# Relative attention: table making moved into the main block, with loads in another order

**Profiler page.** One profiled execution on the slowest core, in us unless ns is written; L12 is line 12 of the kernel. 1 busy time (PEld: TensorE's weight loads), 2 busy tenths in 40 slices (PEclk: granted clock), 3 DMA queues, 4 the chain that ended last, 5 costly groups with the idle time before them and its releaser, 6 DMA issues. The chain is left out here.

```text
span 2689.1 us, 49998 instructions; the slowest of 8 cores (2653.5 to 2689.1 us)
## 1 busy us (share of the span) xinstructions
PE 2169.0 (81%) x17330; PEld 1273.6 (47%) x17330; DVE 1900.3 (71%) x3191; ACT 1747.9 (65%) x3536; POOL 1296.3 (48%) x849
## 2 busy tenths in 40 slices
PE   3888888988988978677777776997888988898856
PEld 1444444444444434444444443665555646464533
DVE  2677777777777855899999998226675758576642
ACT  3888877887888856567676765325665657465612
POOL 4645544544545205688888887103241524233220
PEclk7999999999999999899999999778999999899966
DMA  4999999999999920202020100402222222223200
GB/s 133 320 313 303 308 282 299 314 291 303 302 307 323 312 86 8 41 6 37 2 41 2 25 2 9 123 1 61 64 74 67 69 74 60 76 50 89 58 1 4
DMA packets 196998, 352.29 MB, mean 131 GB/s; under 512 B 25446, under 2 KB 43756, under 8 KB 194988
## 3 DMA queue, kind: packets, MB, share of 16 engines
q1 hardware_dynamic: 195308, 346.40, 43.4%
q10 hardware_dynamic: 1440, 2.70, 0.3%
HBM read 161.84 MB, written 142.87 MB: 113 GB/s over the span
## 5 line engine op out<-in xcount | busy, mean ns | idle before, releaser
L666 POOL TENSOR_TENSOR l1a_prob<-l1a_ex,l1a_rec 128x1024 f32<-128x1024 f32 x256 | 514.9, 2012 | 84.0 <-ACT l1a_rec L623 84.0
L1109 DVE CUSTOM_DVE_ANT_0 l0a_s<-l0a_ring_psum,l0a_rel 128x512 f32<-128x512 f32 x512 | 350.9, 686 | 236.4 <-PE l0a_ring_psum L981 162.3
L1080 ACT ACTIVATE l0a_pc<-l0a_pps_psum 128x640 f32<-128x640 f32 x512 | 356.4, 697 | 90.3 <-PE l0a_pps_psum L972 87.6
L1073 ACT ACTIVATE l0a_ex<-l0a_s,l0a_ntop 128x512 f32<-128x512 f32 x512 | 368.6, 720 | 64.0 <-DVE l0a_ntop L1109 56.5
L988 PE MATMUL l0a_ring_psum<-model_ident,l0a_ex 128*128 128x128 f32 x2048 | 321.8, 281 | 73.3 <-DVE l0a_ntop L1109 70.6
L615 ACT ACTIVATE l1a_ex<-l1a_s_psum 128x1024 f32<-128x1024 f32 x256 | 262.7, 1027 | 177.8 <-PE l1a_s_psum L530 177.3
L1116 DVE COPY l0a_et<-l0a_ring_psum 128x512 f32<-128x512 f32 x512 | 351.6, 688 | 7.6 <-PE l0a_ring_psum L988 5.5
L580 DVE TENSOR_REDUCE l1a_top<-l1a_s_psum 128x128 bf16<-128x1024 f32 x256 | 311.0, 1215 | 8.1 <-PE l1a_s_psum L523 8.1
L587 DVE TENSOR_REDUCE l1a_total<-l1a_ex 128x128 f32<-128x1024 f32 x256 | 309.5, 1209 | 2.5 <-ACT l1a_ex L615 2.4
L906 POOL TENSOR_SCALAR l0a_own_k<-l0a_kk,l0a_marks 128x512 f16<-128x512 f16 x128 | 199.4, 1564 | 227.5 <-PE l0a_ring_psum L981 227.4
L988 PEld LDWEIGHTS l0a_ring_psum<-model_ident,l0a_ex 128*128 128x128 f32 x2048 | 234.2, 143 | 155.3 <-DVE l0a_ntop L1109 97.8
(11 more groups left out here) (340 smaller groups left out, 4170.9 us busy)
## 6 DMA issues: line engine op xcount, KB each, us to landing
scratch<-l0a_pc SPq DMA_DIRECT2D x512, 272.0 KB, 6.1
l0a_rel<-scratch SPq DMA_DIRECT2D x128, 1024.0 KB, 9.5
l2fa_swappedk<-l2fa_rawk SPq DMA_DIRECT2D x192, 64.0 KB, 2.0
l2fa_swappedq<-l2fa_rawq SPq DMA_DIRECT2D x192, 64.0 KB, 2.0
l2f_wqkv<-in_L_ffn_Wqkv SPq DMA_DIRECT2D x6, 1536.0 KB, 7.7
l2f_vev<-l2fa_v SPq DMA_DIRECT2D x48, 128.0 KB, 2.3
l1fw_w<-in_L_ffn_w SPq DMA_DIRECT2D x16, 256.0 KB, 6.0
l2f_wo<-in_L_ffn_Wo SPq DMA_DIRECT2D x6, 512.0 KB, 9.0
```

Of the source, the lines that this page charges most:

```text
L666: nc.gpsimd.tensor_tensor(prob[n % PROBS][:].rearrange("p b q -> p q b"), ex[n % EXS][:], rec[n % EXS][:].rearrange("p (q b) -> p q b", b= ...
L1073: nc.scalar.activation(ex[g % EXS][t][:], s[t][:], ACT.Exp, scale=-1.0, bias=ntop[:, g % 2, t:t + 1]).then_inc(ex_ready, 1)
L1080: nc.scalar.activation(pc[g % KEPT][:, t, :], p_ps[t % 2][:, first_col:first_col + WIN], ACT.Copy).then_inc(pc_ready, 1)
L1109: nc.vector.tensor_tensor_reduce(s[t][:], ring[content_place(TB * g + t) % RING][:], rel[g % RINGS][:, t, :], 1.0, 3.0e38, ALU.add, ALU.mi ...
```

**Old kernel.**

| what | value |
|---|---|
| median of 3 runs | 2688.72 us (2684.95 to 2694.98) |
| the profiled execution | 2690.92 us |
| its span on the slowest core | 2689.1 us |
| TensorE (PE) busy | 2169.0 us, 81% |
| VectorE (DVE) busy | 1900.3 us, 71% |
| ScalarE (ACT) busy | 1747.9 us, 65% |
| GpSimd (POOL) busy | 1296.3 us, 48% |
| packets of the DMA engines | 352.29 MB, mean 131 GB/s |

**Computes.**

```python
q = heads(x @ Wq + bq)
k = heads(x @ Wk + bk)
val = heads(x @ Wv + bv)
pos = _sinusoid_pos_emb(S, D) @ Wp + bp
pos = pos.reshape(S, H, P).transpose(1, 0, 2)
content_score = jnp.einsum('bhsp,bhtp->bhst', q + u, k)
pos_score = jnp.einsum('bhsp,htp->bhst', q + v, pos)
pos_score = _relative_shift(pos_score)
score = (content_score + pos_score) / jnp.sqrt(jnp.float32(P))
weights = jax.nn.softmax(score, axis=-1)
```

**Modification.** The block that made the tables is gone, and its work stands at the head of the main block. The tables' inputs are loaded first on two queues, then what the first jobs need (the weights of q, k and v, the first sequence of `x`, the identity and one bias), then the rest. The first table's product precedes the first q product on TensorE and the other three follow it. VectorE makes the tables group by group, in buffers that the attention uses later, and each head waits for its own table. `qv` is made and split ahead of `qu`, in every sequence. The kernel's clearing on GpSimd and the load of ScalarE's function table no longer stand behind the block.

```diff
-            operands += [("qu", job[1], job[2]), ("qv", job[1], job[2])]
+            operands += [("qv", job[1], job[2]), ("qu", job[1], job[2])]
...
-        with nc.cleanup_on_exit():
...
-            consts = ((wp, "WpS"), (feat, "feat"), (cols, "cols"), (marks, "marks"))
-            late = ((wq, "WqS"), (wk, "WkS"), (wv, "Wv"), (bv, "bv_rows"), (spread, "spread"), (bo, "bo"), (wo, "WoS"))
-            with nc.Block() as block:
-                @block.sync
-                def _(sp):
-                    for dst, src in consts:
-                        sp.dma_start(dst[:], a[src]).then_inc(loaded, 16)
-                    for dst, src in late[:3]:
-                        sp.dma_start(dst[:], a[src]).then_inc(rest_loaded, 16)
-
-                @block.scalar
-                def _(act):
-                    for dst, src in shared_consts:
-                        act.dma_start(dst[:], src).then_inc(rest_loaded, 16)
-                    for dst, src in late[3:]:
...
-                @block.tensor
-                def _(pe):
-                    pe.wait_ge(loaded, 16 * len(consts))
-                    for j in range(GROUPS):
-                        nc.tensor.matmul(pos_ps[j][:], wp[:, j, :], feat[:], start=True, stop=True).then_inc(pos_made, 1)
...
-                    for j in range(GROUPS):
-                        dve.wait_ge(pos_made, j + 1)
-                        nc.vector.tensor_scalar(full[j][:], pos_ps[j][:], cols[:, 4, j:j + 1], None, ALU.add).then_inc(full_ready, 1)
-                    for j in range(GROUPS):
-                        dve.wait_ge(full_ready, j + 1)
-                        nc.vector.tensor_copy(high[j][:], full[j][:]).then_inc(high_ready, 1)
-                    for j in range(GROUPS):
-                        dve.wait_ge(high_ready, j + 1)
-                        nc.vector.scalar_tensor_tensor(out=split[j][:], in0=high[j][:], scalar=lo_of_k, in1=full[j][:],
-                                                       op0=ALU.mult, op1=ALU.add).then_inc(split_ready, 1)
-                    for h in range(H):
-                        nc.vector.memset(pos[h][:, 0:2], 0.0)
-                        dve.wait_ge(split_ready, h // MEMBERS + 1)
-                        nc.vector.tensor_scalar(pos[h][:, 2:], split[h // MEMBERS][:], marks[:, 2 + h % MEMBERS:3 + h % MEMBERS],
-                                                None, ALU.mult)
-                    dve.wait_ge(bias_ready, 2)
-                    dve.wait_ge(rest_loaded, REST)
-                    nc.vector.tensor_copy(m.ident_b[:], m.ident[:])
-
...
+        wp, feat = s[0][:].rearrange("p (j q) -> p j q", j=GROUPS), s[1][:]
+        pos_ps = [ring[0][:], p_ps[1][:, S:2 * S], ring[1][:], ring[2][:]]
+        table_full = [et[0][j] for j in range(GROUPS)]
+        table_high, table_split = [kk[1 + j % 2] for j in range(GROUPS)], [qu[1 + j % 2] for j in range(GROUPS)]
+        needed_first = ((wp, a["WpS"]), (cols[:], a["cols"]))
+        needed_too = ((feat, a["feat"]), (marks[:], a["marks"]))
+        job_consts = ((wq[:], a["WqS"]), (wk[:], a["WkS"]), (wv[:], a["Wv"]))
+        job_consts_too = ((m.xt[:, 0:S], x[:, 0:S]), (m.ident[:], ident), (bv[:], a["bv_rows"]))
+        rest = ((m.xt[:, S:], x[:, S:]), (spread[:], a["spread"]), (bo[:], a["bo"]), (wo[:], a["WoS"]),
+                *((dst[:], src) for dst, src in shared_consts))
+        LOADED, FIRST, REST = 16 * 4, 16 * 6, 16 * len(rest)
         with nc.Block() as block:
...
                     pool.wait_ge(high_ready, n + 1)
+                    if b == 0 and j == 1:
+                        pool.wait_ge(table_ready, H)
...
                         if job[0] == "q":
+                            split(("qv", *job[1:]))
                             split(("qu", *job[1:]))
-                            split(("qv", *job[1:]))
...
+                for dst, src in needed_first:
+                    sp.dma_start(dst, src).then_inc(loaded, 16)
+                for dst, src in job_consts:
+                    sp.dma_start(dst, src).then_inc(first_loaded, 16)
+                for dst, src in rest:
+                    sp.dma_start(dst, src).then_inc(rest_loaded, 16)
                 sp.wait_ge(zeroed, KEPT + GROUPS + 2)
...
+                def table(j):
+                    nc.tensor.matmul(pos_ps[j], wp[:, j, :], feat, start=True, stop=True).then_inc(pos_made, 1)
+
                 def position(g, t):
                     b, j, _ = head_of(g)
+                    if g == 0 and t == 1:
+                        pe.wait_ge(pos_full, 2)
+                    if b == 0 and t == 0:
+                        pe.wait_ge(table_ready, g + 1)
                     if t == 0:
                         pe.wait_ge(split_ready, operand_at["qv", b, j] + 1)
                     if TB * g + t >= 2:
...
                 def content(g, t):
                     b, j, _ = head_of(g)
+                    if g == 0 and t == 0:
+                        pe.wait_ge(pos_full, GROUPS)
...
-                pe.wait_ge(rest_loaded, REST)
+                pe.wait_ge(loaded, LOADED)
+                table(0)
+                pe.wait_ge(first_loaded, FIRST)
                 for i in range(first, last + 1):
+                    if i == 0:
+                        pe.wait_ge(rest_loaded, REST)
...
                             for job in steps.get(i, ()):
                                 if job_part(i, job) == t:
                                     shared(job)
+                                if i == first and t == 2 and job[0] == "q":
+                                    for j in range(1, GROUPS):
+                                        table(j)
...
-                        full_of(("qu", *job[1:]), -inv_scale, bqu[:, job[2]:job[2] + 1], False)
-                        full_of(("qv", *job[1:]), -inv_scale, bqv[:, job[2]:job[2] + 1], True)
+                        full_of(("qv", *job[1:]), -inv_scale, bqv[:, job[2]:job[2] + 1], False)
+                        full_of(("qu", *job[1:]), -inv_scale, bqu[:, job[2]:job[2] + 1], True)
...
+                for dst, src in needed_too:
+                    act.dma_start(dst, src).then_inc(loaded, 16)
+                for dst, src in job_consts_too:
+                    act.dma_start(dst, src).then_inc(first_loaded, 16)
+                nc.scalar.preload_act_table_set(LN_EXP)
                 act.wait_ge(zeroed, KEPT + GROUPS + 2)
-                act.wait_ge(rest_loaded, REST)
-                nc.scalar.preload_act_table_set(LN_EXP)
+                act.wait_ge(bias_ready, 2)
                 for i in range(first, last + 1):
...
+                dve.wait_ge(loaded, LOADED)
+                nc.vector.tensor_tensor(bqv_sum[:], cols[:, 0, :], cols[:, 2, :], ALU.add).then_inc(bias_sum, 1)
+                nc.vector.tensor_tensor(bqu_sum[:], cols[:, 0, :], cols[:, 1, :], ALU.add).then_inc(bias_sum, 1)
+                dve.wait_ge(bias_sum, 2)
+                nc.vector.tensor_scalar(bqv[:], bqv_sum[:], -inv_scale, None, ALU.mult).then_inc(bias_ready, 1)
+                nc.vector.tensor_scalar(bqu[:], bqu_sum[:], -inv_scale, None, ALU.mult).then_inc(bias_ready, 1)
+                for j in range(GROUPS):
+                    dve.wait_ge(pos_made, j + 1)
+                    nc.vector.tensor_scalar(table_full[j][:], pos_ps[j], cols[:, 4, j:j + 1], None, ALU.add).then_inc(pos_full, 1)
+                    dve.wait_ge(pos_full, j + 1)
+                    nc.vector.tensor_copy(table_high[j][:], table_full[j][:]).then_inc(pos_high, 1)
+                    dve.wait_ge(pos_high, j + 1)
+                    nc.vector.scalar_tensor_tensor(out=table_split[j][:], in0=table_high[j][:], scalar=lo_of_k, in1=table_full[j][:],
+                                                   op0=ALU.mult, op1=ALU.add).then_inc(pos_split, 1)
+                    for c in range(MEMBERS):
+                        h = j * MEMBERS + c
+                        nc.vector.memset(pos[h][:, 0:2], 0.0)
+                        dve.wait_ge(pos_split, j + 1)
+                        nc.vector.tensor_scalar(pos[h][:, 2:], table_split[j][:], marks[:, 2 + c:3 + c], None, ALU.mult).then_inc(table_ready, 1)
                 dve.wait_ge(zeroed, KEPT + GROUPS + 2)
+                dve.wait_ge(first_loaded, FIRST)
+                nc.vector.tensor_copy(m.ident_b[:], m.ident[:])
                 for i in range(first, last + 1):
+                    if i == 0:
...
-                                                      (m.eps, "eps"), (m.hm, "hm"))]
+    shared_consts = [(dst, a[name]) for dst, name in ((m.mean_w, "mean_w"), (m.center_w, "center_w"), (m.eps, "eps"), (m.hm, "hm"))]
```

More of the change, by code:

```diff
@@ L759, in attention_schedule, with relative_attention @@
     return steps, {job: n for n, job in enumerate(jobs)}, {operand: n for n, operand in enumerate(operands)}
-def relative_attention(nc, m, tag, a, scratch, shared_consts):
+def relative_attention(nc, m, tag, a, scratch, x, ident, shared_consts):
     inv_scale = 1.0 / float(HD) ** 0.5
```

(56 more changed lines are left out.)

**Outcome.** Run time went down by 0.5%.

| | kernel before | changed kernel |
|---|---|---|
| median of 20 runs each | 2694.36 us | 2680.74 us |
| ratio of the comparison, 95% interval | 1 | 0.995 (0.9927 to 0.9972) |
| first q product, mean of 8 cores | 30.4 us | 12.8 us |
| first position product, mean of 8 cores | 40.3 us | 19.4 us |
| first score, mean of 8 cores | 62.3 us | 46.9 us |

The ratio is of runs in which neither half of the chip ran at a lowered clock (12 of the changed kernel's 20, with a median of 2669.2 us); the plain medians hold the others too. The change gains 0.5%, which at 2685 us is 13.4 us, with an interval of 7.5 to 19.6 us; the forecast was 21 us. Measured a second time, beside another kernel, it came to 0.9969 (0.9941 to 0.9997), or 8.3 us.

What follows compares the result with a forecast made beforehand. The prediction took one chain of waits in the first 63 us to set the pace. Moving the first position product from 40.3 to near 19 us gains 21 us, passed on whole: 2668 us, range 2661 to 2677.

Steps and rivals of the forecast that it cites:

- the forecast was 21 us: Whole kernel: first position product starting near 19 us instead of 40.3, a gain of 21 us passed on to the end.
- one chain of waits: First 63 us: table inputs, table block, first q product, activation, splits, position product, scratch write and first score follow in series.
- the stretch from it to the position product: TensorE, first q product to first position product: q product 2.0 us, three tables 1.5 us each, k product; together 8.5 us.
- the first q product would start at 9 to 11 us: Start of the kernel: estimated from 1.5 MB of first loads, the old load having moved about 1.4 MB by 7.5 us.
- an earlier first position product reaches the end undiminished: From the first score on, heads keep their pace; VectorE needs the first table alone for head 0; gain 21 us.
- the new order of qv and qu costs nothing later: Later heads: qv and qu are swapped, but both are made several heads ahead of use, so the pace stays.
- the strongest way to the other side: Attention's 128 heads: new operand order, GpSimd or VectorE held, costs 0.25 us a head, 32 us less 21, so 2700 us.

**Why the prediction was right in part, and where it failed.**

**That the start of the first attention is one chain of waits, and that the change shortens it.** Right. The tables' inputs land at 5.1 us instead of 14.4, the block border is gone, and the first position product comes 20.9 us sooner as a mean of the cores (19.4 against 40.3 us; the forecast was near 19). This gain is the main cause of the shorter time: the first score came 15.4 us sooner, the first attention ended 14.3 us sooner and the whole execution 12.2 us sooner, as means of eight cores. That the position product came so near to 19 us is in part luck. The first q product was some 2 us later than forecast, and the stretch from it to the position product, put at 8.5 us, was 6.5 us: on the slowest core the second product of the attention, that of k, took 1.02 us where 2.0 were assumed (TensorE's granted clock was 1.00 there; in the kernel before it was 0.50 and the product took 2.08 us).

**That the first q product would start at 9 to 11 us.** Missed by a little: 15.0 us on the profiled slowest core and 12.8 as a mean. TensorE waits for all inputs of the first jobs, and the last of them is the 64 KB bias of v, which it does not read; it landed 12.4 us after its issue on that core, beside 1.8 MB of x on the other queue. With x put last in that queue the product started at 10.6 us as a mean. This is the smaller loss, 2.2 us.

**That an earlier first position product reaches the end undiminished.** This is the step that failed. The first position product came 20.9 us sooner, the first score only 15.4 us. The prediction said that VectorE needs the first table alone for head 0, which is true of head 0 and left out the rest of VectorE's list: all four tables stand ahead of the sum of v, and until that sum gives back the shared PSUM bank TensorE can't begin the second q product (that of the next four heads), behind which stands the last quarter of the second head's position product. SyncE writes two heads before it reads the first back. In all eight traces the first score came 15.6 to 16.4 us after that second q product, wherever the first position product lay. So the first score gained 15.4 us and not 21, and the main cause of this shortfall is VectorE's table work in front of the sum of v: a wait of 7.24 us of TensorE and an empty stretch of five 1.25 us slices in the transfers, which the kernel before did not have. The number that shows it: with the sum of v moved ahead of the last three tables' splits and masks, and nothing else changed, the second q product came 11.6 us after the first instead of 18.5, and the first score 5.9 us sooner (41.0 against 46.9 us). With the masks of those tables made twice, the wait grew to 12.75 us and the first score came 4.8 us later than in the changed kernel beside it. At the end the evidence is weaker. With the sum of v moved the kernel took 0.9927 (0.9879 to 0.9976) of the time before against 0.995 (0.9927 to 0.9972), which by itself does not tell them apart; the mean span of its cores over the timed executions was 8.6 ± 2.2 us below that of the changed kernel with qu first again, measured beside it, whose first score lay 7.1 us later. With the masks made twice the mean span grew by only 1.1 ± 1.7 us.

**Why VectorE was that late.** It had three tables to make after 18.64 us and was done at 32.54, 13.9 us. The first table, made while GpSimd was idle, took 3.2 us (7.17 to 10.4), so three would be 9.6. The other 4.3 us came while GpSimd was at work: the operation that masks a table row took 0.35 us at best and 1.32 at worst. In the kernel before, with GpSimd waiting at the block's border, all sixteen lay between 0.354 and 0.361 us:

```profile
L832 DVE TENSOR_SCALAR l0a_pos<-l0a_pos_split,l0a_marks x16: 354/357/361, 25.1 to 29.2; 128x512 f16<-128x512 f16 x16
```

The changed kernel's line of the same view (ns, least, median, most):

```profile
L1143 DVE TENSOR_SCALAR l0a_pos<-l0a_qu,l0a_marks x16: 345/354/1322, 9.2 to 32.3; 128x512 f16<-128x512 f16 x16
```

One pair from its timeline, two engines at the same moment:

```profile
23.02 1.32 DVE L1143 TENSOR_SCALAR l0a_pos<-l0a_qu,l0a_marks 128x512 f16<-128x512 f16 x1
23.02 1.16 POOL L857 TENSOR_TENSOR l0a_qu<-l0a_x,l0a_high 128x512 f16<-128x512 f32 x1
```

The Trainium skill, "SBUF — State Buffer", section "Who interferes with whom", says that VectorE and GpSimd share one pair of ports, that a VectorE `tensor_scalar` in its two-port mode takes it, and that the later of the two is held until the other's instruction has ended. The trace agrees in kind: 1.32 us is the 1.16 us of GpSimd's operation plus a part of VectorE's own. That the ports are the cause was not tested by a run.

**That the new order of qv and qu costs nothing later.** Right. The kernel before scored 89.8 heads between 160 and 800 us, the changed one 89.7 and, measured again, 89.9; with qu first again it was 89.2. The swap brought nothing to the first score either: with qu first again the first position product came 2.9 us later, counted from the first q product, but the second q product and the first score stayed where they were, since VectorE was later still.

**That the strongest way to the other side was a cost per head.** Wrong in kind: no loss per head is seen. The gain was diminished within the first 48 us, by a wait that the merging of the two blocks made.

**The range.** 2661 to 2677 us rested on a gain passed on whole and on the median of three runs, 2688.72 us. The measured median, 2680.74 us, lies above it: the kernel before measured 2694.36 us beside it, so 6 us of the miss are the level, and 7 us the gain, which was 13.6 us by these medians and not 21. The median of 2669.2 us named with the result lies within the range and near the 2668 forecast, but by luck: with the ratio of 0.995 it stands for a kernel before at 2682.6 us, 6 us below the level that the forecast took, and that makes up for most of the missing gain. Of the forecast of 21 us some 5.5 were lost between the first position product and the first score (15.4 left). At the end 13.4 and 8.3 us were measured by the two ratios and 11.6 ± 1.5 us by the mean spans of the second measurement; what lies between these and 15.4 us has no cause shown.

**What to carry to other kernels.**

When a setup block is merged into a pipeline, read each engine's list in order and ask for every piece of setup which later give-back of a shared buffer now stands behind it; put the give-backs first and the setup that only later heads need behind them. The first item out is not the measure of a pipeline's start: here a queue that writes two heads before it reads one made the second head count as much. Let an engine wait, in one semaphore, only for loads that it reads, and put the long loads last in every queue.

**What the runs showed of the hardware.**

- A load of 64 KB that was the fifth on its queue landed 12.4 us after its issue on the slowest core while the other queue carried 1.8 MB in rows of 14 KB, and 8.4 us after it with those rows last in their queue; the identity just ahead of it, also 64 KB, took 6.8 us. The Trainium skill, "DMA: Bandwidth & Descriptors", section "Queues, rings and completion order", says that each transfer engine takes turns between queues packet by packet. The trace agrees with such sharing: with x put last the bias landed 7.1 to 8.5 us after its issue on the eight cores, and 8.3 to 12.4 us in the changed kernel, so every core lost something, but in one execution the size of the loss varies from core to core (the first q product started between 11.0 and 15.0 us).
- From 2.5 to 10 us the loads ran at 156 to 381 GB/s in slices of 1.25 us, and at 193 to 359 GB/s in the kernel before, with another order of loads.
- TensorE's granted clock was 1.00 (2.4 GHz) from 15 to 26 us of the changed kernel and 0.50 (1.2 GHz) from 30 to 36 us, within and behind the wait of 7.24 us; a q product of two halves took 2.07 us at the lower clock, and 1.02 us at 1.00 in the kernel with the sum of v early, where there was no such wait. The granted clock alone does not give the duration: the first q product, after 7.90 us of idleness, took 2.07 us though the view gives 1.00 for 15 to 17 us.
- The eight cores of one execution differ by up to 47 us in the end of this attention (931.8 to 979.1 us in the changed kernel) though their first scores lie within 3.5 us of each other; in the second measurement of the same kernel the ends differ by only 10 us (942.3 to 952.5). A difference of 5 us in the start can't be seen in one core's span; it took means over many executions, with standard errors of 1.5 to 2.2 us.
